# Latent projections and softmax attention in one program per engine

## What was changed

The two stages become one block. Each stage now returns its engine programs as functions, and a new function runs them one after the other on every engine. SyncE's program of the projections calls `load_first` (three head groups of batch 0) after batch 1's stores, once batch 0's are known to have landed; GpSimd's calls `prepare` (the constants of the attention) after the first batch's norm. Where the attention reuses PSUM or SBUF of the projections, waits on their semaphores stand in for the border. `r1`, `t1` and `t2` of the projections now lie in the space of `pt`, which the attention's exponentials fill.

```diff
+def latent_and_softmax(nc, x1, ..., y_dram, slots):
+    with ExitStack() as ctx:
+        pt = ctx.enter_context(nc.sbuf_tensor("pt", [P, 3, GH, HALF], F32))
+        with ExitStack() as ring:
+            latent = latent_projections(nc, x1, ..., v_dram, ctx, ring, pt)
+        softmax = softmax_attention(nc, qp, kp, v_dram, y_dram, slots, ctx, pt, latent)
+        block = ctx.enter_context(nc.Block())
+        @block.sync
+        def _(sp):
+            latent.sync(sp, softmax.load_first)
+            softmax.sync(sp)
+        @block.gpsimd
+        def _(pool):
+            latent.gpsimd(pool, softmax.prepare)
+            softmax.gpsimd(pool)
...
 # latent_projections, sync
         load_x(1)
         with sp.Fori(0, B - 2) as b:
             batch(b, False)
+        for j in range(4):
+            sp.wait_ge(part_out[j], PARTS + 1)
+        sp.wait_ge(v_out, DMA + 1)
+        early(sp)
         batch(B - 2, True)
         batch(B - 1, True)
...
 # latent_projections, gpsimd
         norm(0)
+        early(pool)
         with pool.Fori(0, B - 1) as b:
...
+    r1 = spare[:, 0:2].rearrange("p a h t -> p (a h t)").rearrange("p (j s) -> p j s", s=S)
+    t1, t2 = (spare[:, 2, 2 * i:2 * i + 2].rearrange("p h t -> p (h t)") for i in range(2))
...
 # softmax_attention
+    psB = [bank("psS0"), bank("psS1")]
+    psA = [bank("psMax0", 2)]
+    psB += [bank("psS2")]
+    psO = bank("psO")
+    psA += [bank("psMax1", 2)]
...
+    def load_first(sp):
+        for g in range(3):
+            load(sp, 0, g)
...
+    def scalar(act):
+        act.wait_ge(latent.l_ready, 4 * B)
...
+    def tensor(pe):
         pe.sem_inc(pv_done, 3)
         pe.wait_ge(const_ready, 7)
+        pe.wait_ge(latent.act_rel, 5 * B)
...
         pe.wait_ge(ones_ready, NG)
+        pe.wait_ge(latent.dve_rel, 4 * B + 1)
```

More of the change, by code:

```diff
@@ L10 @@
+from collections import namedtuple
 from contextlib import ExitStack
@@ new lines, in gpsimd, with norm, batch @@
+    def gpsimd(pool, early):
+        pool.memset(w_v[:], 0.0).then_inc(const_ready, 1)
+        pool.memset(w_up[:], 0.0).then_inc(const_ready, 1)
+        pool.memset(ident[:], 0.0).then_inc(const_ready, 1)
+        pool.memset(inv_d[:], 1.0 / D).then_inc(const_ready, 1)
+        pool.memset(half[:], 0.5).then_inc(const_ready, 1)
+        pool.memset(eps[:], RMS_EPS).then_inc(const_ready, 1)
+        pool.memset(vs[:], 0.0).then_inc(const_ready, 1)
+        pool.wait_ge(const_ready, 7)
+        pool.memset(vs[:, :, :, MHD], 1.0).then_inc(const_ready, 1)
+        pool.affine_select(out=ident[:], in_=ident[:], compare_op=ALU.not_equal, fill=1.0, base=0,
+                           pattern=[[-1, P]], channel_multiplier=1).then_inc(const_ready, 1)
+        def norm(b):
+            pool.wait_ge(sq_ready, b * ST + ST)
+            pool.tensor_tensor(rms[:], ssq[:], inv_d[:], ALU.mult).then_inc(rms_step, 1)
+            pool.wait_ge(rms_step, b * 3 + 1)
+            pool.tensor_tensor(rms[:], rms[:], half[:], ALU.pow).then_inc(rms_step, 1)
+            pool.wait_ge(rms_step, b * 3 + 2)
+            pool.tensor_tensor(rms[:], rms[:], eps[:], ALU.add).then_inc(rms_step, 1)
+        def batch(b, last):
+            for j in range(4):
+                if j == 0 and not last:
+                    norm(b + 1)
+                pool.wait_ge(m_ready, b * 4 + (j + 1))
+                pool.tensor_tensor(part[:, j, 2, :], r1[:, j, :], part[:, j, 1, :], ALU.subtract).then_inc(l_ready, 1)
+        norm(0)
+        early(pool)
+        with pool.Fori(0, B - 1) as b:
+            batch(b, False)
+        batch(B - 1, True)
@@ new lines, in scalar, with squares, transposed, high @@
+    def scalar(act):
+        def squares(b):
+            act.wait_ge(x_in, b * DMA + DMA)
+            for s in range(ST):
+                nc.scalar.activation(xn[:, s, :], xin[:, s, :], ACT.Square, accum_out=ssq[:, s:s + 1]).then_inc(sq_ready, 1)
+        def transposed(b):
+            for i in range(2):
+                act.wait_ge(pe_done, b * PEN + (i + 1))
+                nc.scalar.copy(xT[:, :, i * HALF:(i + 1) * HALF],
+                               ring[(TR0 + i) % 3][:].rearrange("p (c t) -> p c t", c=DC)).then_inc(act_rel, 1)
+        squares(0)
+        transposed(0)
+        act.wait_ge(const_ready, 9)
+        def high(b, j, src):
+            act.wait_ge(part_out[j], b * PARTS + 1)
+            nc.scalar.copy(part[:, j, 0, :], src).then_inc(h_ready, 1)
+        def batch(b, last):
+            act.wait_ge(pe_done, b * PEN + (PE0 + LATENT + 1))
+            nc.scalar.copy(lat[:], ring[3][:]).then_inc(act_rel, 1)
+            if not last:
+                act.wait_ge(rms_step, b * 3 + 3)
+                squares(b + 1)
+            act.wait_ge(pe_done, b * PEN + (PE0 + NOPEK + 1))
+            high(b, K, ring[NOPEK % 3][:])
+            act.wait_ge(rot_ready, b * 2 + 1)
+            high(b, KR, rot[:, 0, :])
+            act.wait_ge(v_out, b * DMA + 1)
+            for i in range(2):
+                act.wait_ge(pe_done, b * PEN + (PE0 + VAL0 + i + 1))
+                nc.scalar.copy(vs[:, 4 * i:4 * i + 4, :, 0:MHD].rearrange("p s h m -> p (s h) m"),
+                               ring[(VAL0 + i) % 3][:].rearrange("p (a m) -> p a m", m=MHD)).then_inc(act_rel, 1)
+            act.wait_ge(pe_done, b * PEN + (PE0 + NOPEQ + 1))
+            high(b, Q, ring[NOPEQ % 3][:])
+            if not last:
+                transposed(b + 1)
+            act.wait_ge(rot_ready, b * 2 + 2)
+            high(b, QR, rot[:, 1, :])
+        with act.Fori(0, B - 1) as b:
+            batch(b, False)
+        batch(B - 1, True)
@@ new lines, in vector, with by_feature, columns, normalise @@
+    def vector(dve):
+        dve.sem_inc(dve_rel, 1)
+        dve.wait_ge(w_in, 10 * DMA)
+        dve.wait_ge(const_ready, 9)
+        def by_feature(w):
+            return w.rearrange("p (h d) -> p d h", h=MH)
+        def columns(w):
+            return w.rearrange("p (d h) -> p d h", h=MH)
+        for c in range(DC):
+            dve.tensor_scalar(columns(w_rk[:, c, :]), by_feature(stage_r[:, c, :]), ln1[:, c:c + 1], None,
+                              ALU.mult).then_inc(w_ready, 1)
+            dve.tensor_scalar(w_lat[:, c, :], w_lat[:, c, :], ln1[:, c:c + 1], None, ALU.mult).then_inc(w_ready, 1)
+        for i, rows in enumerate((slice(0, LAT), slice(LAT, P), slice(LAT, P))):
+            scale = 1.0 if i == 0 else float(MHD) ** -0.5
+            dve.tensor_scalar(columns(w_up[rows, i, :]), by_feature(stage[rows, i, :]), scale, None,
+                              ALU.mult).then_inc(w_ready, 1)
+        def normalise(b):
+            dve.wait_ge(rms_step, b * 3 + 3)
+            dve.reciprocal(rn[:], rms[:]).then_inc(rn_step, 1)
+            dve.wait_ge(rn_step, b + 1)
+            if not (isinstance(b, int) and b == 0):
+                dve.wait_ge(pe_done, (b - 1) * PEN + PE0)
+            for s in range(ST):
+                dve.tensor_scalar(xn[:, s, :], xin[:, s, :], rn[:, s:s + 1], None, ALU.mult).then_inc(xn_ready, 1)
+        normalise(0)
+        def rotate(b, i, use):
+            src = ring[use % 3]
+            dve.wait_ge(pe_done, b * PEN + (PE0 + use + 1))
+            dve.tensor_tensor(t1, src[:], cos[:], ALU.mult).then_inc(rope_step, 1)
+            dve.tensor_tensor(t2[0:64, :], src[64:P, :], sin[0:64, :], ALU.mult)
+            dve.tensor_tensor(t2[64:P, :], src[0:64, :], sin[64:P, :], ALU.mult).then_inc(dve_rel, 1)
+            dve.wait_ge(rope_step, b * 2 + (i + 1))
+            dve.wait_ge(dve_rel, b * 4 + (2 if i == 0 else 5))
+            dve.tensor_tensor(rot[:, i, :], t1, t2, ALU.add).then_inc(rot_ready, 1)
+        def split(b, j, src, rel):
+            dve.wait_ge(h_ready, b * 4 + (j + 1))
+            dve.wait_ge(part_out[j], b * PARTS + 1)
+            dve.tensor_tensor(r1[:, j, :], src, part[:, j, 0, :], ALU.subtract).then_inc(rel, 1)
+        def middle(b, j):
+            dve.tensor_copy(part[:, j, 1, :], r1[:, j, :]).then_inc(m_ready, 1)
+        def batch(b, last):
+            rotate(b, 0, ROPEK)
+            split(b, K, ring[NOPEK % 3][:], dve_rel)
+            dve.wait_ge(dve_rel, b * 4 + 3)
+            middle(b, K)
+            split(b, KR, rot[:, 0, :], r1_ready)
+            dve.wait_ge(r1_ready, b * 2 + 1)
+            middle(b, KR)
+            if not last:
+                normalise(b + 1)
+            split(b, Q, ring[NOPEQ % 3][:], dve_rel)
+            dve.wait_ge(dve_rel, b * 4 + 4)
+            middle(b, Q)
+            rotate(b, 1, ROPEQ)
+            split(b, QR, rot[:, 1, :], r1_ready)
+            dve.wait_ge(r1_ready, b * 2 + 2)
+            middle(b, QR)
+        with dve.Fori(0, B - 1) as b:
+            batch(b, False)
+        batch(B - 1, True)
@@ new lines, in tensor, with transposes, project, batch @@
+    def tensor(pe):
+        pe.wait_ge(const_ready, 9)
+        def transposes(b, first):
+            pe.wait_ge(xn_ready, b * ST + ST)
+            for i in range(2):
+                if not first:
```

(329 more changed lines are left out.)

614 lines of the change are left out of this document (128 added, 486 removed).

## What the kernel has to compute

```python
def mla(xn, W_kvd, W_qd, W_ku, W_qu, W_vu, W_ropeq, W_ropek, W_o):
    kv_lat = xn @ W_kvd
    q_lat = xn @ W_qd
    k = (kv_lat @ W_ku).reshape(B, S, NH, HH)
    q = (q_lat @ W_qu).reshape(B, S, NH, HH)
    v = (kv_lat @ W_vu).reshape(B, S, NH, HD)
    q_rope = (q_lat @ W_ropeq).reshape(B, S, NH, HH)
    k_rope = (xn @ W_ropek).reshape(B, S, NH, HH)
    k_rope = k_rope * cos + rotate_half(k_rope) * sin
    q_rope = q_rope * cos + rotate_half(q_rope) * sin
    ...
    scores = where(causal, einsum('bqhd,bkhd->bhqk', qq, kk) * scale, min)
    y = einsum('bhqk,bkhd->bqhd', softmax(scores), v)
    return y @ W_o
```

## Where the time went without the edit

| | |
|---|---|
| median of 3 runs | 1750.95 us (1748.74 to 1754.82) |
| profiled execution, its own time | 1750.52 us |
| its span in the trace | 1748.8 us |
| TensorE busy in the span | 1495.9 us, 86% |
| VectorE busy | 1013.9 us, 58% |
| ScalarE busy | 744.0 us, 43% |
| GpSimd busy | 336.1 us, 19% |

### One profiled run, no edit

One profiled execution on the slowest core, in us unless ns is written; L12 is line 12 of the kernel. 1 busy time (PEld: TensorE's weight loads), 2 busy tenths in 40 slices (PEclk: granted clock), 3 DMA queues, 4 the chain that ended last, 5 costly groups with the idle time before them and its releaser, 6 DMA issues. The chain is left out here.

```text
span 1748.8 us, 27506 instructions
## 1 busy us (share of the span) xinstructions
PE 1495.9 (86%) x8921; PEld 996.0 (57%) x8921; DVE 1013.9 (58%) x1799; ACT 744.0 (43%) x1770; POOL 336.1 (19%) x402
## 2 busy tenths in 40 slices
PE   6999999999996585299999999995968858999993
PEld 5677777777765342134444434442326747888882
DVE  6546445455442478286767757763505555657876
ACT  3512421421410343026676656663754423455643
POOL 3100100100101244300000000000005647504336
PEclk9999999999988788569999999997988969999997
DMA  4000100100101375542343433464025503535424
GB/s 135 25 25 1 48 24 0 48 24 0 49 1 50 94 251 213 127 100 63 82 92 73 100 74 74 94 217 112 16 81 185 182 23 121 172 104 158 151 89 137
DMA packets 119410, 157.95 MB, mean 90 GB/s; under 512 B 14336, under 2 KB 92544, under 8 KB 116224
## 3 DMA queue, kind: packets, MB, share of 16 engines
q1 hardware_dynamic: 113152, 139.67, 27.7%
q0 software_dynamic: 6144, 16.79, 3.1%
HBM read 89.97 MB, written 66.06 MB: 89 GB/s over the span
## 5 line engine op out<-in xcount | busy, mean ns | idle before, releaser
L1042 DVE TENSOR_REDUCE sm_mx<-sm_psMax 128x2 f32<-128x1024 f32 (+3 forms) x384 | 354.1, 954 | 200.3 <-PE sm_psMax L1132 115.9
L1095 ACT ACTIVATE sm_pt<-sm_psS 128x512 f32<-128x512 f32 (+3 forms) x768 | 327.9, 494 | 190.9 <-PE sm_psS L1186 149.4
L1129 PE MATMUL sm_psMax<-sm_ks,sm_qs 96*128 96x512 bf16 (+3 forms) x768 | 218.2, 348 | 49.5 <-DMA sm_vp<-v_rows 44.0
L1183 PE MATMUL sm_psS<-sm_qs,sm_ks 99*128 99x512 bf16 (+3 forms) x768 | 216.0, 334 | 28.2 <-DMA sm_qs<-sm_mt 21.2
L1183 PEld LDWEIGHTS sm_psS<-sm_qs,sm_ks 99*128 99x128 bf16 x768 | 69.4, 98 | 200.6 <-ACT sm_pt L1095 131.8
L1169 PE MATMUL psO<-sm_pt,sm_vp 128*32 128x512 f32 (+3 forms) x1536 | 163.9, 499 | 3.0 <-ACT sm_yb L1081 2.1
L1129 PEld LDWEIGHTS sm_psMax<-sm_ks,sm_qs 96*128 96x128 bf16 x768 | 73.4, 102 | 107.6 <-issue 50.3
L513 PE MATMUL psX<-kx,qf 128*128 128x256 f32 x512 | 116.4, 390 | 0.0
L461 PE MATMUL psX<-xs,kf 128*128 128x257 f32 x512 | 115.9, 380 | 0.0
L513 PEld LDWEIGHTS psX<-kx,qf 128*128 128x128 f32 x512 | 100.2, 196 | 15.1
L1132 PE MATMUL sm_psMax<-sm_mask,sm_ident 128*128 128x128 bf16 x512 | 108.1, 230 | 0.0
(11 more groups left out here) (254 smaller groups left out, 2847.5 us busy)
## 6 DMA issues: line engine op xcount, KB each, us to landing
x_slots<-sm_clear SPq DMA_DIRECT2D x2, 4864.0 KB, 21.5
ex_xg<-x_slots SPq DMA_DIRECT2D x76, 128.0 KB, 2.1
y_slots<-ex_y_rows SPq DMA_DIRECT2D x76, 128.0 KB, 1.7
v_rows<-lp_vs SPq DMA_DIRECT2D x4, 2048.0 KB, 9.5
sm_vp<-v_rows SPq DMA_DIRECT2D x16, 512.0 KB
y_cols<-sm_yb SPq DMA_DIRECT2D x32, 256.0 KB, 2.3
rt_yT<-y_cols SPq DMA_DIRECT2D x8, 1024.0 KB, 6.7
k_parts<-lp_part SPq DMA_DIRECT2D x24, 256.0 KB, 2.4
```

The lines of the kernel that those rows point to most:

```text
L1042: dve.tensor_reduce(mx[par][:, part, i, 2 * jj:2 * jj + 2], psA[u % 2][:, :, 0:w], AX.X, ALU.max).then_inc(max_used, 1)
L1095: nc.scalar.activation(pt[k % 3][:, j, 0:n], psB[(k * GH + j) % 3][:, 0:n], ACT.Exp).then_inc(e_ready, 1)
L1129: last = pe.matmul(psA[u % 2][:, a, 0:w], q[0:QK_ROWS, j, i * P:(i + 1) * P], kk[0:QK_ROWS, j, part * HALF:part * HALF + w], start=True, s ...
L1183: done = pe.matmul(psB[(k * GH + j) % 3][:, 0:n], ks[g][:, j, i * P:(i + 1) * P], qs[g][:, j, q0:q0 + n], start=True, stop=not diagonal)
```

## A guess before measuring

A border and a load, not an engine, bound the 32.6 us before the first maxima; with batch 3's cast 22 to 23 us later, maxima start at 721 instead of 731, saving 10 us: 1741 us, within 1722 to 1755.

## On the chip

Slower: a run takes 0.79% more time than it did.

The changed kernel took 1764.0 us as the median of 7 runs (1761.26 to 1770.65), against 1749.19 us before: ratio 1.0079, 95% interval 1.0065 to 1.0092. It became slower, by 14.8 us between the medians and clear of the noise. The profiled execution took 1765.04 us, with a span of 1763.3 us.

What follows compares the result with a forecast made beforehand.

Steps and rivals of the forecast that it cites:

- the step that was put at no cost: GpSimd's constants at the start of the projections: they move to a stretch where GpSimd idles, instructions and arithmetic unchanged, no cost given.
- The step that sized batch 3's wait: Projections' end: early loads hold SyncE's queue until about 691 us; ScalarE's Q cast of batch 3 moves from 685.32 to 708.
- the mechanism: Border: first maxima directly follow VectorE's last cast, saving 32.6 us if loads were free; batch 3's wait leaves 10 us.
- What follows kept its pace: Behind the border: maxima, exponentials and later loads were to keep their pace, so the 10 us saved would remain.
- The way to the other side: Loads and stores share DMA engines and stretch; batch 3 moves about 40 us, kernel about 1758 us; slower given 0.14.

## Afterwards

### Why the prediction was wrong

The prediction was 1741 us, 10 us faster, and the kernel took 1764.0 us, 14.8 us slower. Two of its steps failed, each by about 10 us. It gave no price to the constants that GpSimd now writes at the start of the projections, and it priced too low the wait of batch 3, the last one, for the stores of batch 2.

**The main cause of the slowdown is the step that was put at no cost: that GpSimd's constants "move to a stretch where it idles".** GpSimd did idle there, but VectorE works there. Four memsets of about 3.5 us each ran beside seven small `tensor_scalar` operations that the first transposes wait for, and these took 11.8 us instead of 1.6; TensorE began the projections 10.0 us later against the stage's own start. With the four memsets alone moved behind the projections the kernel took 1752.96 us, 1.0012 times the time before (0.9999 to 1.0025) where the changed kernel has 1.0079, and the operations took 0.3 us again. The Trainium skill, "SBUF — State Buffer", section "Who interferes with whom", says that GpSimd shares a pair of SBUF ports with VectorE, that `tensor_scalar` can take both, that the later of two such instructions then waits for the whole of the first, and that `tensor_reduce` never does. The traces agree: VectorE's ends fall on the memsets' ends, and its reductions beside the same memsets kept their 1.82 and 5.04 us.

**The step that sized batch 3's wait was short by 12 us.** Batch 3's casts write the buffer `part` that batch 2's stores read, and these stores now stand behind the early loads in SyncE's queue. The prediction took the queue as free when the loads had been issued, at about 691 us, and the stores behind them at their usual 4.0 us for K and 9.2 for Q. With the memsets out of the way the last load was indeed issued by 690.6. But the K stores then took 16.45 us to issue, while the engines still moved 1.7 of the loads' 6.3 MB. ScalarE waited 37.0 us for them already before batch 3's first cast, that of K, where the prediction had only the cast of Q wait; the cast of Q came at 720.6 instead of 708. VectorE's last cast ended at 731.6 instead of the forecast 721, the attention's first maximum came as it started, at 731.11, against 730.98 before, and the 10 us of gain were 0. The control is the kernel with the memsets moved and the loads put back behind all stores: 1754.86 us, 1.0015 times the time before, so the early loads had exchanged one wait for another.

**What held of the mechanism.** The first maximum did come with VectorE's last cast instead of 32.6 us behind it, and batch 3 did wait for batch 2's stores. With the memsets moved, the same loads issued one batch later, behind batch 2's stores, removed that wait and brought the first maximum to 703.3 us and the kernel to 1744.06 us (0.9953). The loads of 48 and 32 rows cut into pieces of 16, in the change's own place, cut the wait from 37.0 to 15.5 us and gave 1734.44 us (0.9906). The Trainium skill, "DMA: Bandwidth & Descriptors", section "Why a DMA increments its semaphore by 16 and not by 1", says that a DMA uses the largest number of engines, up to 16, that divides the slowest dimension of both its source and its destination. The traces agree in direction: the engines' share goes down to 0.29 under loads most of whose bytes have a leading dimension of 3 or 2, and stays over 1 with 16 rows.

**What follows kept its pace only in part.** From the first maximum to the first exponential it is 38.2 us in both kernels. But in the attention's last batch SyncE clears the slots of the mixture of experts with two DMAs, and the step with this clearing took 3.6 us more in the changed kernel (48.9 us instead of 45.2). It took as much or a little more in every kernel with the two stages in one block and the loads in their old shape, and 43.1 us with the loads in pieces of 16 rows; its cause is not known, and putting the zeros first in SBUF did not change it. With -0.9 us at the start, 10.0 for the memsets, 0.1 for the border and its loads, 3.6 there and 1.7 in the later stages, the 14.5 us between the spans are accounted for. The 1.7 us were not examined; runs of one kernel differ by more.

**The way to the other side** that the prediction named, batch 3 late by about 40 us because loads and stores stretch each other, came nearly true (with the memsets moved its last cast came 33 us late), but by itself it only cancelled the gain.

### What to carry to other kernels

Before work moves to an idle stretch of GpSimd, read what VectorE does in that stretch: here `tensor_scalar` on SBUF paid for it (11.8 us instead of 1.6), reductions from PSUM did not. Before loads move ahead in a DMA queue, ask which store stands behind them and who waits for the buffer that it reads; count until the queue has drained, not until the last load has been issued. Here, with the memsets out of the way, the place behind the stores that someone waits for was worth 9 us over the place ahead of them (1744.06 us against 1752.96).

### What the runs showed of the hardware that was not expected

Behind a row of four GpSimd memsets, only one or two short VectorE operations on SBUF got through at the end of each memset; five of the seven took 3.4 to 3.6 us instead of 0.3. Loads of 16 rows moved 168 to 212 GB/s, half of the stores' 406 in the same trace, though the share of the 16 DMA engines was as high (1.04 to 1.08 and 1.05). The clearing of the slots lands in 24.4 to 24.7 us in every kernel with the two stages in one block instead of 21.5, with the same two DMAs.
